# A decoder kernel: self attentions scoring two pairs ahead, the last expert layer per tile and by expert, and identity products before the norms' transposes

### What does this kernel compute?

```python
h_norm = layer_norm(h, rn_g, rn_b)
g = softmax(einsum('bsd,ed->bse', h_norm, router_w))          # E = 4
top2_w, top2_idx = top_k(g, 2)
top2_w = top2_w / (sum(top2_w) + 1e-8)
hid = einsum('bsd,edh->bseh', h, w1)                          # H = 256
hid = relu(layer_norm(hid, ln_g, ln_b))
expert_out = einsum('bseh,ehd->bsed', hid, w2)
out = sum(take(expert_out, top2_idx) * top2_w)
x = x + layer_norm(out, on_g, on_b)
```

### What was edited?

- `attention` writes the scores of pair i+2 ahead of the transposes of pair i, in both self attentions; VectorE's and ScalarE's order in the loop stays.
- In the second self attention ScalarE writes both halves of the values; VectorE wrote the second half before. The second values product now comes ahead of the scores of pair 1.
- The last expert layer: VectorE takes statistics of each tile straight from PSUM, GpSimd takes the power per tile, ScalarE normalises from PSUM to SBUF (the copy `hraw` is gone), transposes and down products go by expert for four tiles at a time, and VectorE adds each expert's weighted output to `facc` at once. The output norm goes by half, its offset `on_b` is added to `X` by GpSimd.
- `keep_warm(n)` puts n products of the identity with itself in front of six of the groups of transposes that follow a norm (7, 15, 20, 19, 15 and 20 of them). Nothing reads their result.

```diff
+    H_BANKS = (4, 6, 2)
+    F_BANKS = (2, 3, 4, 5)
...
+            rsqrt()
             rsqrt(1)
-            rsqrt()
-            for g in range(FGS):
-                pool.wait_ge(h_vare, g + 1)
-                v, o = (t[:, FG * g:FG * (g + 1), :].rearrange("p t e -> p (t e)") for t in (hvare, hrstd))
-                G.tensor_tensor(o, v, neghalf[:, 0:FG * E1], ALU.pow).then_inc(h_rstd, 1)
+            for t in range(PAIRS):
+                pool.wait_ge(h_vare, t + 1)
+                G.tensor_tensor(hrstd[:, t, :], hvare[:, t, :], neghalf[:, 0:E1], ALU.pow).then_inc(h_rstd, 1)
+            pool.wait_ge(wf_loaded, 5 * DMA)
+            pool.wait_ge(ln_out, 8 * PAIRS)
+            G.tensor_tensor(X[:], X[:], on_b[:].unsqueeze(1).to_broadcast([P, PAIRS, D]), ALU.add).then_inc(bias_added, 1)
...
-            act.wait_ge(v1_psum, 1)
-            for e in range(2):
-                A.activation(value_slots(att[1]["v"][:, 0:HALF], e), bank[2][0:2 * SEQ, 0:HALF * KV1 * DH].rearrange("p (g d) -> p g d", d=DH).unsqueeze(2)
-                             .to_broadcast([2 * SEQ, HALF * GROUPS, 2, DH]), ACT.Copy, scale=keymask[:, e:e + 1]).then_inc(v1_act, 1)
+            act.wait_ge(constants_set, 6)
+            for part in range(2):
+                act.wait_ge(v1_psum, part + 1)
+                for e in range(2):
+                    A.activation(value_slots(att[1]["v"][:, HALF * part:HALF * (part + 1)], e), bank[2 + part][0:2 * SEQ, 0:HALF * KV1 * DH]
+                                 .rearrange("p (g d) -> p g d", d=DH).unsqueeze(2).to_broadcast([2 * SEQ, HALF * GROUPS, 2, DH]),
+                                 ACT.Copy, scale=keymask[:, e:e + 1]).then_inc(v1_act, 1)
...
+            def normalise_hidden(t):
+                act.wait_ge(h_shift, t + 1)
+                for e in range(E1):
+                    A.activation(hn[:, t, HC * e:HC * (e + 1), :].rearrange("p c h -> p (c h)"),
+                                 bank[H_BANKS[t % 3] + e // 2][:, H1 * (e % 2):H1 * (e % 2 + 1)], ACT.Identity,
+                                 scale=hrstd[:, t, e:e + 1], bias=hshift[:, t, e:e + 1]).then_inc(h_norm, 1)
+            def transposed_hidden(ge):
+                g, e = ge // E1, ge % E1
+                for c in range(HC):
+                    n = HC * e + c
+                    act.wait_ge(hT_psum, HC * ge + c + 1)
+                    A.activation(hT[g][:, n, :, :], bank[c][:].rearrange("p (t q) -> p t q", t=FG), ACT.Relu,
+                                 scale=col_at["f_ln_g"][:, n:n + 1], bias=col_at["f_ln_b"][:, n:n + 1]).then_inc(hT_ready, 1)
+            for t in range(HALF_TILES):
+                normalise_hidden(t)
             act.wait_ge(lg1_ready, 1)
             A.activation(gate1["eq"][:], gate1["val2"][:], ACT.Exp).then_inc(lg1_exp, 1)
-            for t in range(PAIRS):
-                for j in range(2):
-                    act.wait_ge(h_psum, 2 * t + j + 1)
-                    A.activation(hraw[:, t, 2 * j:2 * j + 2, :], bank[2 * (t % 2) + j][:].rearrange("p (e h) -> p e h", e=2),
-                                 ACT.Copy).then_inc(h_copied, 1)
-            for g in range(FGS):
-                for n in range(E1 * HC):
-                    act.wait_ge(hT_psum, E1 * HC * g + n + 1)
-                    A.activation(hT[g][:, n, :, :], bank[n % 4][:].rearrange("p (t q) -> p t q", t=FG), ACT.Relu,
-                                 scale=col_at["f_ln_g"][:, n:n + 1], bias=col_at["f_ln_b"][:, n:n + 1]).then_inc(hT_ready, 1)
+            normalise_hidden(4)
+            normalise_hidden(5)
+            transposed_hidden(0)
+            transposed_hidden(1)
+            normalise_hidden(6)
+            transposed_hidden(2)
+            normalise_hidden(7)
+            for ge in range(3, FGS * E1):
+                transposed_hidden(ge)
...
-            layer_norm(X, (ZN, Z), (1, 0), add_to_x((4, 5), back_psum, (7, 8)))
+            layer_norm(X, (Z, ZN), (0, 1), add_to_x((4, 5), back_psum, (7, 8)))
...
+            def statistics(t):
+                for e in range(E1):
+                    if e % 2 == 0:
+                        dve.wait_ge(h_psum, 2 * t + e // 2 + 1)
+                    V.bn_stats(hst[:, t, e, :], bank[H_BANKS[t % 3] + e // 2][:, H1 * (e % 2):H1 * (e % 2 + 1)]).then_inc(h_stats, 1)
+                if t:
+                    shift_of(t - 1)
+                dve.wait_ge(h_stats, E1 * (t + 1))
+                for e in range(E1):
+                    V.bn_aggr(hmv[:, t, e, :], hst[:, t, e, :]).then_inc(h_aggr, 1)
+                dve.wait_ge(h_aggr, E1 * (t + 1))
+                V.tensor_scalar(hvare[:, t, :], hmv[:, t, :, 1], EPS, None, ALU.add).then_inc(h_vare, 1)
+            def shift_of(t):
+                dve.wait_ge(h_rstd, t + 1)
+                V.scalar_tensor_tensor(hshift[:, t, :], hmv[:, t, :, 0], -1.0, hrstd[:, t, :], ALU.mult, ALU.mult).then_inc(h_shift, 1)
+            for t in range(HALF_TILES):
+                statistics(t)
             dve.wait_ge(lg1_psum, 1)
-            lg = bank[4][:, 0:PAIRS * E1].rearrange("p (t e) -> p t e", e=E1)
-            bc = [P, PAIRS, E1]
             link(V.reduce_max(gate1["m1"][:], lg, AX.X))
             V.tensor_tensor(gate1["val2"][:], lg, gate1["m1"][:].unsqueeze(2).to_broadcast(bc), ALU.subtract).then_inc(lg1_ready, 1)
+            for t in range(HALF_TILES, PAIRS):
+                statistics(t)
+            shift_of(PAIRS - 1)
...
+            def weigh_expert(ge):
+                g, e = ge // E1, ge % E1
+                dve.wait_ge(f_psum, ge + 1)
+                for k in range(FG):
+                    t = FG * g + k
+                    o, w = bank[F_BANKS[ge % 4]][:, k * P:(k + 1) * P], gate1["w"][:, t, e:e + 1]
+                    if e == 0:
+                        V.tensor_scalar(facc[:, t, :], o, w, None, ALU.mult).then_inc(f_done, 1)
+                    else:
+                        dve.wait_ge(f_done, FG * (ge - 1) + k + 1)
+                        V.scalar_tensor_tensor(facc[:, t, :], o, w, facc[:, t, :], ALU.mult, ALU.add).then_inc(f_done, 1)
+            def out_statistics(h):
+                tiles = range(HALF_TILES * h, HALF_TILES * (h + 1))
                 for t in tiles:
+                    dve.wait_ge(f_done, FG * E1 * h + FG * (E1 - 1) + t % FG + 1)
+                    V.bn_stats(st[:, t, :], facc[:, t, :]).then_inc(dve_chain, 1)
+                chain[0] += HALF_TILES
+                dve.wait_ge(dve_chain, chain[0])
                 for t in tiles:
+                    V.bn_aggr(mv[:, t, :], st[:, t, :]).then_inc(dve_chain, 1)
+                chain[0] += HALF_TILES
+                dve.wait_ge(dve_chain, chain[0])
+                V.tensor_scalar(vare[:, HALF_TILES * h:HALF_TILES * (h + 1)], mv[:, HALF_TILES * h:HALF_TILES * (h + 1), 1],
+                                1.0, EPS, ALU.mult, ALU.add).then_inc(ln_vare, 1)
+                for t in tiles:
+                    V.scalar_tensor_tensor(ZN[:, t, :], facc[:, t, :], mv[:, t, 0:1], on_g[:], ALU.subtract, ALU.mult).then_inc(out_scaled, 1)
+            def write_out(h):
+                norms[0] += 1
+                dve.wait_ge(ln_rstd, norms[0])
+                for t in range(HALF_TILES * h, HALF_TILES * (h + 1)):
+                    dve.wait_ge(out_scaled, t + 1)
+                    V.scalar_tensor_tensor(X[:, t, :], ZN[:, t, :], rstd[:, t:t + 1], X[:, t, :], ALU.mult, ALU.add).then_inc(x_updated, 1)
             dve.wait_ge(wf_loaded, 5 * DMA)
+            for ge in range(E1 + 1):
+                weigh_expert(ge)
+                if ge == E1 - 1:
+                    out_statistics(0)
+            dve.wait_ge(bias_added, 4)
+            write_out(0)
+            for ge in range(E1 + 1, FGS * E1):
+                weigh_expert(ge)
+            out_statistics(1)
+            write_out(1)
...
+            def keep_warm(products):
+                for _ in range(products):
+                    T.matmul(bank[0][:, 0:P], ident[:], ident[:], start=True, stop=True)
...
                 scores(0)
-                if L:
-                    scores(1)
                 values_out()
-                if not L:
-                    scores(1)
+                scores(1)
                 for sem_ready, count in values_first:
                     pe.wait_ge(sem_ready, count)
                 for i in range(PAIRS):
-                    if 1 <= i < PAIRS - 1:
-                        scores(i + 1)
+                    if i + 2 < PAIRS:
+                        scores(i + 2)
                     transpose_probs(i)
...
+            keep_warm(7)
             transpose_tokens(ZN, 0, 1, zT_psum)
...
+            keep_warm(15)
             transpose_tokens(ZN, 0, 3, zT_psum)
...
+            keep_warm(20)
             transpose_tokens(Z, 0, 4, zT_psum)
...
+            keep_warm(19)
             transpose_tokens(Z, 0, 5, zT_psum)
...
-            attention(1, at_masked, lambda: values1(0), lambda: values1(1), ((v1_ready, 2), (v1_act, 2)), (), wo1[:], col_at["d_bv"])
```

(129 more changed lines are left out.)

### What did one profiled run look like?

How to read it: one execution, slowest core, us unless ns; L and a number is a source line. 1 busy time by engine, 2 the same in 40 slices (tenths; PEclk the granted TensorE clock), 3 DMA queues, 4 the chain that set the end, 5 groups by cost and what they waited for, 6 DMA issues and landing times.

```text
span 1105.8 us, 18855 instructions
## 1 busy us (share of the span) xinstructions
PE 1004.9 (91%) x6528; PEld 814.0 (74%) x6528; DVE 713.2 (64%) x1640; ACT 591.8 (54%) x1324; POOL 315.7 (29%) x277
## 2 busy tenths in 40 slices
PE   5778899999999999999999999988999967699774
PEld 3454788988888898898888889874677744467454
DVE  4843878878877887887887788741211166543596
ACT  3433766766676676676667667630433313255341
POOL 7203033323314323332331433300312146200120
PEclk9989999999999999999999999999899988799797
DMA  4000001011110100101111010000455700374000
GB/s 137 2 29 28 29 30 55 28 46 38 36 47 28 56 28 30 53 28 48 35 40 43 28 56 28 1 1 1 133 150 159 229 4 2 112 216 121 1 1 17
DMA packets 25579, 59.44 MB, mean 54 GB/s; under 512 B 2980, under 2 KB 16292, under 8 KB 25540
## 3 DMA queue, kind: packets, MB, share of 16 engines
q1 hardware_dynamic: 25540, 58.91, 17.2%
HBM read 58.44 MB, written 0.46 MB: 53 GB/s over the span
## 4 chain that ended last, share of the span: by engine, by line
PE 78%; DVE 12%; issue 4%; ACT 3%; POOL 1%; DMA 1%; DVEq 0%; POOLq 0%; SPq 0%; ACTq 0%
PE psum L1318 12%; PE psum L1310 6%; PE psum L1326 6%; PE psum L1328 6%; PE psum L1327 6%; PE psum L1312 6%; PE psum L1311 6%; PE psum L1455 5%; PE psum L1443 5%; DVE work L945 2%; PE psum L1400 2%; PE psum L1416 2%; PE psum L1495 2%; PE psum L1515 2%; DVE pTB_lo L961 2%
## 5 line engine op out<-in xcount | busy, mean ns | idle before, releaser
L945 DVE TENSOR_REDUCE work<-psum 128x1 f32<-128x500 f32 x336 | 224.7, 676 | 104.0 <-PE psum L1312 104.0
L683 ACT ACTIVATE work<-psum,work 128x500 f32<-128x500 f32 x336 | 223.0, 678 | 46.2 <-DVE work L947 46.2
L1318 PEld LDWEIGHTS psum<-ident_sb,work 128*125 128x125 f32 x1344 | 194.1, 188 | 22.6
L1318 PE MATMUL psum<-ident_sb,work 128*125 128x128 f32 x1344 | 196.7, 273 | 0.0
L1310 PE MATMUL psum<-cT_hi,q_hi 128*128 128x500 f32 x336 | 152.6, 454 | 10.9 <-ACT work L683 8.7
L690 ACT ACTIVATE pTB_hi<-psum 125x512 fp32r<-125x512 f32 x192 | 111.3, 598 | 79.3 <-PE psum L1318 76.8
L1312 PE MATMUL psum<-cT_hi,q_lo 128*128 128x500 f32 x336 | 131.0, 390 | 0.0
L1311 PE MATMUL psum<-cT_lo,q_hi 128*128 128x500 f32 x336 | 130.7, 389 | 0.0
L690 ACT ACTIVATE pTA_hi<-psum 125x512 fp32r<-125x512 f32 x144 | 86.1, 598 | 72.8 <-PE psum L1318 72.2
L961 DVE TENSOR_TENSOR pTB_lo<-psum,pTB_hi 125x512 fp32r<-125x512 f32 x192 | 119.8, 679 | 5.1 <-ACT pTB_hi L690 5.1
L501 POOL CAST cn_hi<-craw 125x768 fp32r<-125x768 f32 x32 | 26.4, 824 | 221.7 <-PE psum L1328 120.2
(11 more groups left out here) (238 smaller groups left out, 1769.1 us busy)
## 6 DMA issues: line engine op xcount, KB each, us to landing
craw<-ctx_in SPq DMA_DIRECT2D x16, 750.0 KB
ctraw<-ctxT_in SPq DMA_DIRECT2D x16, 750.0 KB, 4.2
ect<-ctxT_in SPq DMA_DIRECT2D x16, 750.0 KB, 6.7
ecr<-ctx_in SPq DMA_DIRECT2D x16, 672.0 KB
w1s<-w_in SPq DMA_DIRECT2D x8, 256.0 KB, 3.3
w2s<-w_in SPq DMA_DIRECT2D x8, 256.0 KB, 2.9
ecr<-ctx_in SPq DMA_DIRECT2D x16, 78.0 KB
fw_sb<-fw_in SPq DMA_DIRECT2D x2, 512.0 KB, 5.0
```

Source lines behind the costliest of these rows:

```text
L683: A.activation(prow[t % 2][:, c * CW:(c + 1) * CW], bank[c][:, 0:CW], ACT.Exp, bias=nmax[:, t % 2:t % 2 + 1], accum_out=csum[:, t, c:c + 1 ...
L945: V.reduce_max(cmax[:, t % 2, c:c + 1], bank[c][:, 0:CW], AX.X).then_inc(chunk_max, 1)
L1318: ins = T.transpose(bank[3 + c][0:KW, j * P:(j + 1) * P], prow[t % 2][:, (CB * c + j) * KW:(CB * c + j + 1) * KW], ident[:])
```

### How long did it take before?

| | us |
|---|---|
| median of 3 runs (lowest, highest) | 1105.17 (1103.36, 1105.89) |
| profiled execution, its own time | 1107.58 |
| its span in the trace | 1105.8 |
| TensorE matmul busy | 1004.9 (91%) |
| VectorE busy | 713.2 (64%) |
| ScalarE busy | 591.8 (54%) |
| GpSimd busy | 315.7 (29%) |
| mean granted clock of TensorE | 0.961 |

### What was expected?

TensorE was taken to set the time over most of the span, waits between engines at the norms, second self attention and last experts. 17 + 8 + 3 = 28 us took 1105.2 to 1077 us, range 1068 to 1087.

### What happened to the run time?

The edit saved 2.5% of the run time.

The changed kernel takes 1076.32 us (median; 1075.44 to 1079.63), against 1104.26 us for the kernel before on the same chip. The ratio is 0.9748, with a 95% interval of 0.9725 to 0.9771: 27.9 us faster. The forecast was 1077 us.

What follows compares the result with a forecast made beforehand.

Steps and rivals of the forecast that it cites:

- The last block ends 17 us earlier, half-clock time included: Last expert block, 77 us from 1029 to the end: overlapping its stages per tile and by expert saves 17 us.
- The walk behind the forecast: Last expert block in the new order: hidden products about 25 us, eight experts 23, tail about 5 plus store 3.3.
- Identity products hold the full clock, 2 to 2.5 us at each of four norms, 8 us: Four norms outside the last block: products fill pauses of 4 to 5 us, saving 2 to 2.5 us each, together 8.
- Scores two ahead bring 2 us in the second self attention, and the values 1 us: Second self attention: scores two ahead remove one of two equal waits, some 2 us, plus 1 us from the values.
- The first self attention: nothing: First self attention: already bound by VectorE, so the change gains nothing there.
- the rival: Half-clock identity products overrun each norm by 3 us, ScalarE holds the last block's old length: 1112 us; slower 0.02.

### Why was the forecast right in sum, and which of its steps missed?

The forecast was 1077 us (28 us faster: 17 by the last expert block, 8 by the clock behind four norms, 3 by the second self attention). Measured: 1076.32 us against 1104.26, ratio 0.9748 (0.9725 to 0.9771). The sum came out, but one of its terms had nothing behind it and the largest was too small. What makes the kernel faster is the new order of the last expert block, and behind it the identity products. The misses (3 us too much for the attentions, 2 to 4 us too little for the last block) cancelled; that the sum came within 1 us is luck.

**The main cause is the new order of the last expert block.** With that block alone changed, the kernel took 1087.24 us against 1104.84, 17.6 us faster (ratio 0.9836, interval 0.9818 to 0.9853). With only that block put back into the changed kernel, it took 1096.08 us, 19.8 us above 1076.32. In the profiles the block went from 76.8 to 55.7 us, and to 57.4 us with that block alone changed. Of these 19.4 us, 12.3 are time in which TensorE runs nothing (5.7 of them behind its last product), and 7.1 are its busy time: the same products ran at a mean granted clock of 0.91 instead of 0.81, without any identity product. That the clock alone did it is ruled out: with 20 identity products ahead of the old block that block took 75.9 us, and the block before would still take an estimated 67.4 us if TensorE's busy time in it (49.3 us) shrank to that of the changed block without identity products (39.9 us), against 55.7 us measured.

**"The last block ends 17 us earlier, half-clock time included."** The mechanism was right and the size was low: the profile shows 21.1 us, with the full clock. The walk behind the forecast said 25 us to the last hidden product, 23 us for eight experts, and 5 us plus 3.3 us of store. The trace has 25.9, 22.2 and 7.6 us, in sum 55.7. The walk's own terms sum to 56.3 us, so 20.5 us less than before; the forecast took only 17 of them.

**What the order is worth, by its parts.** The largest stretch is that between the last hidden product and the last down product, 34.5 to 22.2 us: transposes of one expert and down products of the one before alternate every 2.66 us, so TensorE has 0.6 us of waits left where it had 8.8, and the granted clock is 1.00 instead of 0.90. It took the same 22.2 us without the identity products, and 34.3 us in the old order with them. Starting the hidden products ahead of the router is the next: with the router first again the kernel took 1082.79 us, 6.5 us more, as the first hidden product came 12.0 us into the block instead of 6.3. That was expected at 2 to 4 us. The first hidden product starts a chain (statistics, power, shift, norm) that runs through to the last down product, and with the router first the last hidden product ended 32.9 us into the block: later than in the kernel before (29.0 us), as the hidden products per tile wait for ScalarE's norms of older tiles (0.3 to 1.3 us each time). So the work per tile pays in this stretch only together with the early start (25.9 us). The tail behind the last down product went from 13.3 to 7.6 us; that part was read from the traces and not tested alone.

**"Identity products hold the full clock, 2 to 2.5 us at each of four norms, 8 us."** Right in kind: the granted clock behind the second cross attention's norm was 0.50 before (6 us at the 1.2 GHz level) and 1.00 after, with TensorE busy for 3.37 of the 3.6 us ahead of it, nearly all with identity products. The size per norm was right at two norms of the changed kernel's profile and wrong at two. The stretch with the second cross attention's norm shrank by 2.1 us; that of the second self attention by 0.4 us up to its rotary products and 1.6 us from there to its scores; that ahead of the first experts' first product by 0.5 us; and in the first cross attention the query products took 26.0 us instead of 26.2. The gain is not the same in each execution either. In two of the other kernels with the same products, the one with the old last block and the one with the old attentions, the clock held (1.00) and the query products took 24.3 us, and ahead of the second self attention's scores two of the four profiles with the products show 10.2 to 10.3 us, as the kernel before does (10.35), and two 8.8 us. All six groups together are worth 10.2 us (1086.56 us without them against 1076.32); the two were timed beside different runs of the kernel before, and by their ratios to it (0.9832 and 0.9748) it is 9.3 us. So the sum over the norms was near, by parts that were not as forecast. The last block's share of it is 1.8 us, which the forecast had put into its 17; that leaves 7.5 to 8.4 us for the others. The Trainium skill, page "TensorE: Matmul & The Clock Gate", in the section on what is actually happening, says that the array runs at 1.2 GHz when idle and at 2.4 GHz when busy; the rows of this case agree at three norms, with 0.50 behind pauses of 3.6 to 4.8 us before and 1.00 where identity products filled them. At the first cross attention they did not hold it: 0.54 in spite of them.

**"Scores two ahead bring 2 us in the second self attention, and the values 1 us."** This step failed: its 3 us did not come. With nothing but the new attentions the kernel took 1104.42 us against 1104.84 (ratio 0.9994, 0.9984 to 1.0004). The forecast had seen that the scores of a pair and the normalisation of an older one ended together, at 926.9 us, and still counted 2 us for removing one of two equal waits. VectorE's order in the loop was left: it takes the mask of pair i+2 behind the normalisation of pair i-1, that one waits for the values products of that pair, and these stand behind the transposes of the next. So two pairs took 10.38 us with the new order alone and 10.2 us with the old. In the changed kernel's own profile single stretches of two pairs were shorter (9.6, 8.9 and 10.4 us), and yet the whole attention took 47.6 us as before. One thing stays open: with the old attentions put back into the changed kernel the time was 1080.02 us, 3.7 us above (2.9 by the ratios, with intervals that overlap). The second self attention shows no such gain in the profiles: it took 46.4 us there.

**"The first self attention: nothing."** Its profiled stretch, up to the first query product of the cross attention, is 3.4 us shorter after, and the new attentions alone shorten it by 4.1 us in their profile (68.64 against 72.71). In those profiles the transposes of its second pair run at the full clock (1.1 us for eight) and in that of the kernel before largely at half (1.77 us). But the kernel with the new attentions alone was not faster by its timed runs, and in its profile 3.1 of the 4.1 us are lost again between there and the end of the second cross attention. So this is not a gain that can be claimed for the order; that the place where the clock falls has shifted would explain it, and is not shown.

**The terms add up.** 17.6 us by the block alone, 10.2 us by the identity products and 0.4 us by the attentions give 28.2 us, against 27.9 measured (27.3 with the 9.3 us by ratios). The ratios' intervals are 2 to 10 us wide, so that the terms meet this closely is in part chance.

**The range and the rival.** The way to a slower kernel was that identity products overrun the norms at half clock and that ScalarE holds the last block. Neither happened: 20 of them took 4.63 us and ended before the norm did, and ScalarE was busy for 15.17 of the 22.2 us of the experts' stretch.

### What carries over to other kernels?

Where stages over all tiles follow one another, order the work per tile and by the unit that the next engine can start on, and put first what begins the longest chain: here that gave 18 to 20 of 28 us with the same products, in part by shorter waits and in part as the clock fell less. Products that nobody reads can hold TensorE's clock over a short wait, at no cost that shows here as they ended before the wait did; but they did so at some norms in every profile (the second cross attention's, 2 us) and at others in only half of them. Before moving one of two waits that end together, find the order that keeps the other; with the scores' wait alone removed two pairs took 10.38 us, against 10.2.

### What did the runs show of the hardware?

**The clock can fall behind the products that should hold it.** In the changed kernel 15 identity products ran until 0.6 us before the transposes ahead of the first cross attention's queries. TensorE waited 0.61, 0.37 and 0.87 us between these products, the two groups of transposes and the queries, and from 69.2 us, with work in hand, the granted clock was 0.54 for 2.8 us and 0.90 for the next 4. The query products, 26.2 us before, took 26.0 us. In the profiles of the kernels with the old last block and with the old attentions, with the same 15 products there, the granted clock stayed at 1.00 and they took 24.3 us. The same page of the Trainium skill, TensorE: Matmul & The Clock Gate, says in its section on what is actually happening that the gate's windows run freely and do not start with the kernel, so that the point of change varies; no run here tests that, but the kernel with the old last block has the same instructions as the changed one up to here, and the clock held in the profile of the one and fell in that of the other.

**A GpSimd add held a tiny VectorE operation for its whole length.** In the changed kernel's timeline the shift of the last tile, of 128x4 elements, takes 0.14 us elsewhere and 2.31 us beside GpSimd's add of the output norm's offset:

```profile
1048.61 0.14 DVE L1138 SCALAR_TENSOR_TENSOR hshift<-hmv,hrstd 128x4 f32<-128x4 f32 x1
...
1050.36 2.36 POOL L577 TENSOR_TENSOR X<-X,on_b_sb 128x1024 f32<-128x1024 f32 x1
1050.43 2.31 DVE L1138 SCALAR_TENSOR_TENSOR hshift<-hmv,hrstd 128x4 f32<-128x4 f32 x1 [1.12 <-POOL hrstd L574]
```

It shows in all five profiles with the new last block (2.31 or 2.32 us in the four others). The Trainium skill, page "SBUF — State Buffer", section "SBUF: two separate sides", says that a VectorE operation with two SBUF inputs and a GpSimd one that reads SBUF share a port pair under an exclusive lock, so that the later one waits for the whole instruction; the rows agree, both end within 0.03 us of each other. Here it cost nothing that can be seen, as TensorE went from expert to expert without idle from 1050.36 us on.
